# Attention biases as a ninth matmul in PSUM; projection and value groups copied out by ScalarE and summed on GpSimd

### What does this kernel compute?

```python
x = x + attn(layernorm(x))     # x: 16 x 2048 x 1024
x = x + ffn(layernorm(x))
def attn(h):                   # 16 heads of 64
    q, k, v = split((h @ w_in.T + b_in).reshape(b, l, 16, 192), 3)
    att = softmax(einsum('blhd,bmhd->blmh', q, k) / 8, axis=2)
    opt = einsum('blmh,blhd->blhd', att, v)   # m is summed over att alone
    return opt @ w_out.T + b_out
def ffn(h):                    # h_prev: h one row later, zeros first
    xr = mu_r * h + (1 - mu_r) * h_prev
    xk = mu_k * h + (1 - mu_k) * h_prev
    return sigmoid(xr @ W_r.T) * (square(relu(xk @ W_k.T)) @ W_v.T)
```

### Which lines change?

The biases of V and O are no longer added by GpSimd. They are split at the start into three bf16 parts that lie in three partitions, and a matmul with ones (3 x 128 by 3 x 512) opens each V and O group. Both halves of O are copied out by ScalarE and added to x on GpSimd (before: the first half so, the second half added by VectorE out of PSUM). For the FFN value groups of the first half, ScalarE copies the group out, and GpSimd makes gate times value, x plus value, and their sum (before: VectorE made (gate + 1) times value out of PSUM, GpSimd one sum). In the last window some norm and mix items move in the order, and VectorE keeps the last tile.

```diff
@@ last_block, last_stages
-    put(60, "vbias", 7, 3)
...
-        put(59 + 2 * lt, "norm", "ln2", 7, lt)
+        if lt < 2:
+            put(59 + 2 * lt, "norm", "ln2", 7, lt)
...
+    add(("norm", "ln2", 7, 2))
...
-    add(("mixr", 7, 2))
     add(("mixk", 7, 1))
...
     add(("mixr", 7, 1))
+    add(("mixr", 7, 2))
@@ tensor
+                if what in ("V", "O"):
+                    if g == gno[("V", 0, 0, 0)]:
+                        e.wait_ge(s_bias, 16)
+                        e.wait_ge(s_ini, 3)
+                    bc = (0 if what == "V" else 1024) + b * 512
+                    e.matmul(po, ones3[0:3, :], bias3[0:3, bc:bc + 512], start=True, stop=False)
...
-                    mm = e.matmul(po, lhs, rhs, start=(m == 0), stop=(m == 7))
+                    mm = e.matmul(po, lhs, rhs, start=(m == 0 and what not in ("V", "O")), stop=(m == 7))
@@ vector
                     if w < 7 or lt < 3:
-                        e.wait_ge(s_oa, 4 * w + lt + 1)
+                        e.wait_ge(s_oa, 8 * w + 2 * lt + 2)
...
-                if what == "O" and (b == 1 or (a == 7 and c == 3)):
+                if what == "O" and a == 7 and c == 3:
...
-                elif what == "G":
+                elif what == "G" and (b == 1 or a == 7):
@@ scalar
-                elif what == "O" and b == 0 and (a < 7 or c < 3):
+                elif what == "O" and (a < 7 or c < 3):
+                    k = 2 * c + b
...
-                        e.wait_ge(s_oa, 4 * a + c - 1)
+                        e.wait_ge(s_oa, 8 * a + k - 1)
                     e.wait_ge(s_grp, g + 1)
-                    e.activation(tb(c % 2), pacc[g % 2][:, :], AF.Copy).then_inc(BF[g % 2], 1)
+                    e.activation(tb(k % 2), pacc[g % 2][:, :], AF.Copy).then_inc(BF[g % 2], 1)
...
+                elif what == "G" and b == 0 and a < 7:
+                    n = 4 * a + c
+                    if n >= 2:
+                        e.wait_ge(s_gu, n - 1)
+                    e.wait_ge(s_grp, g + 1)
+                    e.activation(fvt(n % 2), pacc[g % 2][:, :], AF.Copy).then_inc(BF[g % 2], 1)
@@ gpsimd
-            elif kind == "xb":
-                ...
-                e.tensor_tensor(xr_[lt][:, :], xr_[lt][:, :], bo, op=OP.add).then_inc(s_xb, 1)
...
-                    e.tensor_tensor(tb(k % 4), tb(k % 4), bv[:, b * 512:(b + 1) * 512], op=OP.add).then_inc(s_vb, 1)
...
-                elif what == "O" and b == 0 and (a < 7 or c < 3):
-                    e.wait_ge(s_xb, 4 * a + c + 1)
+                elif what == "O" and (a < 7 or c < 3):
+                    if b == 0:
+                        e.wait_ge(s_x[x_cnt[("xload", a, c)][0]], 16 * x_cnt[("xload", a, c)][1])
                     e.wait_ge(*ev(g))
-                    xh = xr_[c][:, 0:512]
-                    e.tensor_tensor(xh, tb(c % 2), xh, op=OP.add).then_inc(s_oa, 1)
+                    xh = xr_[c][:, b * 512:(b + 1) * 512]
+                    e.tensor_tensor(xh, tb((2 * c + b) % 2), xh, op=OP.add).then_inc(s_oa, 1)
...
                 elif what == "G" and a < 7:
                     k = 4 * b + c
+                    e.wait_ge(*ev(gno[("R", a, b, c)]))
                     e.wait_ge(*ev(g))
                     xh = xr_[c][:, b * 512:(b + 1) * 512]
+                    if b == 0:
+                        n = 4 * a + c
+                        e.tensor_tensor(tr(k), tr(k), fvt(n % 2), op=OP.mult).then_inc(s_gm, 1)
+                        e.tensor_tensor(xh, xh, fvt(n % 2), op=OP.add).then_inc(s_gu, 1)
+                        e.wait_ge(s_gm, n + 1)
+                        e.wait_ge(s_gu, n + 1)
                     e.tensor_tensor(xh, tr(k), xh, op=OP.add).then_inc(s_fin, 1)
```

More of the change, by code:

```diff
@@ L102, in window_groups @@
             put(56 + lt, "xload", w, lt)
-            put(60 + lt, "xb", w, lt)
     else:
@@ L116, in last_block @@
         put((36, 38, 53)[lt], "vmul", 7, lt)
-    put(60, "vbias", 7, 3)
     for lt in range(4):
         put(50 + lt, "xload", 7, lt)
-        put(52 + lt if lt < 3 else 59, "xb", 7, lt)
     for lt in range(3):
@@ L350, in build_program @@
     wpk = nc.dram_tensor("wpk", [14, 128, 4096], F32, kind="ExternalInput")
-    cols_in = nc.dram_tensor("cols_in", [128, 32], F32, kind="ExternalInput")
+    cols_in = nc.dram_tensor("cols_in", [128, 48], F32, kind="ExternalInput")
     ident_in = nc.dram_tensor("ident_in", [128, 128], BF16, kind="ExternalInput")
-    rows_in = nc.dram_tensor("rows_in", [128, 2048], F32, kind="ExternalInput")
     out_tm = nc.dram_tensor("out_tm", [NSEQ, T, C], F32, kind="ExternalOutput")
@@ L356, in build_program @@
     wscr = nc.dram_tensor("wscr", [14, 128, 4096], BF16, kind="Internal")
+    bscr = nc.dram_tensor("bscr", [3, 2048], BF16, kind="Internal")
     ctx = ExitStack()
@@ L379, in build_program @@
     ident = sb("ident", 128, BF16)
-    rows = sb("rows", 2048, F32)
-    cols = sb("cols", 32, F32)
+    bias3 = sb("bias3", 2048, BF16)
+    ones3 = sb("ones3", 128, BF16)
+    bpart = sb("bpart", 3 * 16, BF16)
+    brest = sb("brest", 2 * 16, F32)
+    fv = sb("fv", 2 * 512, F32)
+    cols = sb("cols", 48, F32)
     bq8 = sb("bq8", 8, F32)
@@ L400, in build_program @@
     s_const = sem("cols_loaded")
-    s_bias = sem("rows_loaded")
+    s_bpart = sem("bias_part")
+    s_bst = sem("bias_stored")
+    s_bias = sem("bias_loaded")
     s_w0 = [sem("w_first%d" % i) for i in range(2)]
@@ L431, in build_program @@
     s_al = sem("alpha_step")
-    s_vb = sem("v_bias_added")
+    s_gm = sem("gated")
+    s_gu = sem("fv_added")
     s_vp = sem("opt_made")
     s_oa = sem("o_added")
-    s_xb = sem("bias_added")
     s_prev = sem("prev_made")
@@ L555, in mu3, with fvt @@
         return cols[:, o + 4 * hf:o + 4 * hf + 4].unsqueeze(2).to_broadcast([128, 4, 128])
-    bv = rows[:, 0:1024]
-    bo = rows[:, 1024:2048]
+    def fvt(i):
+        return fv[:, i * 512:(i + 1) * 512]
     @block.tensor
@@ L675, in _ @@
                     if w < 7 or lt < 3:
-                        e.wait_ge(s_oa, 4 * w + lt + 1)
+                        e.wait_ge(s_oa, 8 * w + 2 * lt + 2)
                     else:
                         e.wait_ge(*ev(gno[("O", w, 0, lt)]))
-                    e.wait_ge(*ev(gno[("O", w, 1, lt)]))
+                        e.wait_ge(*ev(gno[("O", w, 1, lt)]))
                     src = xr_[lt]
@@ L721, in _ @@
                 e.wait_ge(s_al, 22)
-                e.wait_ge(s_vb, 64)
                 for half in range(2):
+                    e.wait_ge(*ev(gno[("V", 7, half, 3)]))
                     if half == 0:
@@ L838, in _ @@
                     e.activation(tb(k % 4) if a < 7 else v7(k), pacc[g % 2][:, :], AF.Copy).then_inc(BF[g % 2], 1)
-                elif what == "O" and b == 0 and (a < 7 or c < 3):
-                    if c < 2 and a == 7:
+                elif what == "O" and (a < 7 or c < 3):
+                    k = 2 * c + b
+                    if k < 2 and a == 7:
                         e.wait_ge(s_fin, 56)
-                    elif c < 2:
+                    elif k < 2:
                         e.wait_ge(s_vp, 8 * (a + 1))
                     else:
-                        e.wait_ge(s_oa, 4 * a + c - 1)
+                        e.wait_ge(s_oa, 8 * a + k - 1)
                     e.wait_ge(s_grp, g + 1)
-                    e.activation(tb(c % 2), pacc[g % 2][:, :], AF.Copy).then_inc(BF[g % 2], 1)
+                    e.activation(tb(k % 2), pacc[g % 2][:, :], AF.Copy).then_inc(BF[g % 2], 1)
                 elif what == "F":
@@ L850, in _ @@
                     if k < 2:
-                        e.wait_ge(s_oa, 4 * (a + 1) if a < 7 else 31)
+                        e.wait_ge(s_oa, 8 * (a + 1) if a < 7 else 62)
                     else:
@@ L883, in _ @@
             kind = item[0]
+            if item == ("xl", 22):
+                e.memset(ones3[:, :], 1.0).then_inc(s_ini, 1)
+                rest = cols[:, 32:48]
+                for i in range(3):
+                    part = bpart[:, 16 * i:16 * (i + 1)]
+                    e.tensor_copy(part, rest).then_inc(s_bpart, 1)
+                    e.wait_ge(s_bpart, 2 * i + 1)
+                    if i < 2:
+                        left = brest[:, 16 * i:16 * (i + 1)]
+                        e.tensor_tensor(left, rest, part, op=OP.subtract).then_inc(s_bpart, 1)
+                        e.wait_ge(s_bpart, 2 * i + 2)
+                        rest = left
             if kind == "wload" and item[1] < 2:
@@ L910, in _ @@
                                 op0=OP.mult, op1=OP.mult).then_inc(s_rstd, 1)
-            elif kind == "xb":
+            elif kind == "vmul" and item[2] < 3:
                 _, w, lt = item
-                i, cnt = x_cnt[("xload", w, lt)]
-                e.wait_ge(s_x[i], 16 * cnt)
-                e.wait_ge(s_bias, 16)
-                e.tensor_tensor(xr_[lt][:, :], xr_[lt][:, :], bo, op=OP.add).then_inc(s_xb, 1)
-            elif kind in ("vmul", "vbias") and (kind == "vbias" or item[2] < 3):
-                _, w, lt = item
```

(29 more changed lines are left out.)

### What does the profiler show before the change?

One profiled execution on the slowest core, in us unless ns is written; L12 is line 12 of the kernel. 1 busy time (PEld: TensorE's weight loads), 2 busy tenths in 40 slices (PEclk: granted clock), 3 DMA queues, 4 the chain that ended last, 5 costly groups with the idle time before them and its releaser, 6 DMA issues.

```text
span 1576.2 us, 24749 instructions; the slowest of 8 cores (1567.9 to 1576.2 us)
## 1 busy us (share of the span) xinstructions
PE 1225.7 (78%) x5824; PEld 408.6 (26%) x5824; DVE 1417.1 (90%) x2397; ACT 1299.6 (82%) x1456; POOL 796.3 (51%) x843
## 2 busy tenths in 40 slices
PE   3676679869886898669888899749884798789648
PEld 2221223223222232213222233213321232223114
DVE  5699989889989899999989799989989999999974
ACT  5689989688889889889978799879987889899632
POOL 3111125393356725683353925684357725694672
PEclk9877989879999899869999999959987799999869
DMA  8999476577755344613652134413543134434432
GB/s 239 190 170 187 85 134 159 127 130 158 243 107 133 82 160 143 133 33 124 212 134 81 55 134 167 118 64 115 193 115 87 54 124 157 119 110 148 146 103 85
DMA packets 155818, 207.17 MB, mean 131 GB/s; under 512 B 122720, under 2 KB 122720, under 8 KB 142688
## 3 DMA queue, kind: packets, MB, share of 16 engines
q1 hardware_dynamic: 154144, 186.73, 39.9%
q0 software_dynamic: 1536, 18.88, 9.4%
HBM read 172.02 MB, written 37.75 MB: 133 GB/s over the span
## 4 chain that ended last, share of the span: by engine, by line
issue 37%; DVE 28%; PE 20%; POOL 8%; ACT 3%; DMA 3%; DVEq 1%; SPq 0%; POOLq 0%; ACTq 0%
PE pacc L641 14%; DVE srow L665 9%; DVE srow L661 8%; PE sg L579 5%; DVE tmp L765 2%; DVE x_ln L661 2%; ACT srow L784 2%; DVE st L683 2%; DVE st L684 2%; DMA wbuf<-wscr 1%; POOL x_r L1012 1%; DVE x_r L759 1%; POOL optT L1019 1%; POOL xrT L952 1%; POOL xkT L964 1%
## 5 line engine op out<-in xcount | busy, mean ns | idle before, releaser
L784 ACT ACTIVATE srow<-srow,nm 128x2048 f32<-128x2048 f32 x404 | 807.1, 2000 | 92.9 <-DVE srow L665 92.3
L579 PE MATMUL sg<-kb,qb 64*128 64x512 bf16 x2048 | 347.6, 419 | 256.9 <-DVE srow L665 101.2
L665 DVE TENSOR_SCALAR_CACHE_REDUCE srow<-sg,nm 128x1024 f32<-128x1024 f32 x404 | 507.3, 1280 | 30.7 <-PE sg L579 28.8
L661 DVE TENSOR_SCALAR_CACHE_REDUCE srow<-sg 128x1024 f32<-128x1024 f32 x404 | 485.2, 1220 | 18.6 <-PE sg L579 12.4
L784 ACT ACTIVATE x_ln<-x_ln,nm 128x2048 f32<-128x2048 f32 x108 | 216.4, 2003 | 67.4 <-DVE x_ln L665 67.4
L641 PE MATMUL pacc<-wbuf,optT 128*128 128x512 bf16 x928 | 236.8, 402 | 14.1 <-DMA wbuf<-wscr 13.2
L641 PE MATMUL pacc<-hT,wbuf 128*128 128x512 bf16 x768 | 195.7, 401 | 7.7 <-ACT kb L820 4.0
L579 PEld LDWEIGHTS sg<-kb,qb 64*128 64x128 bf16 x2048 | 65.5, 96 | 513.0 <-issue 513.0
L1024 POOL TENSOR_TENSOR x_r<-tmp,x_r 128x512 f32<-128x512 f32 x56 | 71.4, 1275 | 215.5 <-DVE tmp L765 215.5
L641 PE MATMUL pacc<-wbuf,hT 128*128 128x512 bf16 x576 | 148.9, 405 | 14.2 <-DMA hT<-opb 13.7
L665 DVE TENSOR_SCALAR_CACHE_REDUCE x_ln<-sg,nm 128x1024 f32<-128x1024 f32 x108 | 138.4, 1282 | 22.1 <-PE sg L579 21.1
(11 more groups left out here) (85 smaller groups left out, 1350.0 us busy)
## 6 DMA issues: line engine op xcount, KB each, us to landing
wbuf<-wscr SPq DMA_DIRECT2D x91, 1024.0 KB, 5.6
x_r<-x_in SPq DMA_DIRECT2D x50, 512.0 KB, 8.3
out_tm<-x_r SPq DMA_DIRECT2D x64, 256.0 KB, 2.4
wscr<-wpk POOLq DMA_DIRECT2D x14, 1024.0 KB, 12.7
hscr<-kb SPq DMA_DIRECT2D x24, 256.0 KB, 8.4
x_ln<-x_in SPq DMA_DIRECT2D x8, 512.0 KB, 14.4
srow<-x_in SPq DMA_DIRECT2D x6, 512.0 KB, 18.0
srow<-wscr SPq DMA_DIRECT2D x3, 1024.0 KB, 5.3
```

Of the source, the lines that this page charges most:

```text
L579: mm = e.matmul(sg[(2 * n + ab) % 3][:, h * 512:(h + 1) * 512], qb[r0:r0 + 64, qo:qo + 128], kb[r0:r0 + 64, ko + h * 512:ko + (h + 1) * 51 ...
L661: e.tensor_scalar(s_rows(r, 0), src, 1.0, BIG, op0=OP.mult, op1=OP.min, accum_out=col).then_inc(s_row, 1)
L665: e.tensor_scalar(s_rows(r, 1), src, 1.0, nm[:, (r % 4) * 2:(r % 4) * 2 + 1], op0=OP.mult, op1=OP.min, accum_out=col).then_inc(s_row, 1)
L784: e.activation(s_full(r), s_full(r), AF.Exp, bias=nm[:, (r % 4) * 2 + 1:(r % 4) * 2 + 2], scale=-1.0, accum_out=zb[:, zc:zc + 1]).then_inc ...
```

### How long did it take before?

| | us |
|---|---|
| time, median of 3 (lowest, highest) | 1579.29 (1575.59 to 1582.62) |
| profiled execution: its time | 1577.79 |
| profiled execution: span of the slowest core | 1576.2 |
| VectorE busy | 1417.1 (90%) |
| ScalarE busy | 1299.6 (82%) |
| TensorE busy | 1225.7 (78%) |
| GpSimd busy | 796.3 (51%) |

### What was predicted before the run?

The prediction took VectorE, busy 90% of the span, to set the pace where the change acts; 1579 + 40 (queue) - 10 (value groups) - 3 (end) gave about 1606 us, range 1585 to 1624.

### Did it help?

Slower: a run takes 2.2% more time than it did.

The changed kernel takes 1.0224 times as long as the kernel before (95% interval 1.0193 to 1.0255), some 35 us more. The profiled execution took 1614.97 us, its slowest core 1613.4 us. Runs in which the cores of one die had a lower granted clock are left out of every ratio; they pull the plain median of the four timed runs up to 1625.23 us.

The account below looks back on a forecast made before the run.

Parts of the forecast that it names:

- The step on the queue: GpSimd's sums before the second layer norm wait behind mixes: 10 us more in each of four windows, 40 us.
- The sums saved on VectorE are mostly spent in the chain: Output projection: the 21 us of sums taken off VectorE mostly go into copy, GpSimd sum, statistics (0.6 + 1.3 us).
- The 10 us for the value groups: FFN first-half value groups: of 19 us of products off VectorE some 10 are kept, as ScalarE copies in the same steps.
- The other side: VectorE's stall at the statistics is made good later, as GpSimd sets the FFN start: about 1555 us; chance of faster 0.1.
- the 3 us expected at the end: End of the kernel: a gain of 3 us, subtracted in the sum.

### Why was the prediction right?

**The main cause.** Moving the second-half sum of the output projection from VectorE to GpSimd made the kernel slower, because each engine works its list off in order and GpSimd's list has the row mix of the FFN (6.3 us a tile) ahead of two of those sums, on which VectorE's layer-norm statistics wait. With these sums alone put back on VectorE the kernel took 1570.42 us, 0.9950 of the kernel before, against 1.0224 for the whole change: the sums cost 43 us, more than the whole loss of 35, and the rest of the change together gained 8. With the mix alone moved behind the sums, from step 15 to 18, the kernel took 1.0028, and the total wait before the statistics fell from 57.8 to 19.1 us.

**The step on the queue was right in place and size.** The prediction read from the order of work and from one trace of the kernel before that, of the four row tiles of a window, the statistics of tile 2 would wait about 7 us for a mix and a sum, and those of tile 3 for one mix more, in the four windows with the early mix, and put that at 10 us a window, 40 us in all. (The terms it names for tile 3, a mix of 6.3 us and two sums of 1.27 us, make only 8.8 us, so over 1 us of its 10 has no source.) The changed kernel shows waits of 6.1 and 5.0 us for the two tiles in one such window, 12.4 to 13.1 us for all four tiles in each of the four, and only 2.3 us in each of the three windows where the mix comes later. Those four windows grew by 47.4 us together. Two runs with the mix moved from step 15 to 18 price the order on the queue at an estimated 39 us: 31 us came back with the mix moved in the changed kernel, while the same move cost the kernel before 8 us, because the FFN key groups then wait for the mix (4.41 us in the last window). In the changed kernel's trace ScalarE's copy is there at 1209.98, the sum on GpSimd starts only at 1215.50 as the mix ahead of it ends, and VectorE has been idle since 1210.8. The Trainium skill ("PSUM — Partial Sum Buffer", Engine vs sequencer instructions) calls the queues of ScalarE, VectorE and GpSimdE strict FIFO; the trace agrees.

**"The sums saved on VectorE are mostly spent in the chain" was right, and a little too kind.** The prediction gave the 21 us of sums no gain, since ScalarE's copy and GpSimd's sum (0.6 + 1.3 us) stand between the matmul and the statistics. With the mix out of the way VectorE still waited 0.77 us for them where it had added 0.69 us itself. In steps 10 to 18 of window 6 the kernel with the sums on VectorE needed 27.41 us, and the one with the sums on GpSimd and no mix ahead 28.33 us, though VectorE had 1.5 us less to do. Over windows 1 to 7 the difference in these steps is 3.4 us in the mean of eight cores.

**The 10 us for the value groups were right.** Of the 19 us of products about half was to be kept, since ScalarE has to copy in the same steps. Steps 42 to 50 became 1.6 us shorter (19.7 instead of 21.4) in five of the windows, and 11.2 us over all seven. A little went again behind them: steps 50 to 58 grew by 0.2 to 0.4 us in windows 2 to 6, whose cause is open, and by 2.4 us in window 1, where TensorE waited 2.0 us for the weights of a Q group. No run has the value groups alone, so this term rests on the trace.

**Left out: the ninth matmul and the weights of the output projection.** The prediction named the 128 short matmuls and gave them no time. Without them, and with the mix at step 18 in both, the kernel was about 11 us faster (0.9959 against 1.0028): with a V group in every step TensorE had no room left (busy 15.42 of 15.61 us in six such steps, which took 14.11 us without the short matmuls), and the steps with the V groups grew by 1.6 to 2.5 us a window in the mean of eight cores. On the other side, the kernel before waited 5.29, 3.73 and 4.17 us in windows 1, 2 and 4 for the weights of the output projection, the changed one 1.45, under 0.4 and 1.20 us. The trace shows the load of these weights issued later into its window in the kernel before (24.2 us after the start of window 1, against 22.7), behind transfers of V products on the same SyncE list, and GpSimd made a V product with its bias in 2.4 us there and in 1.04 us without. That this is why the load comes earlier was read from the two traces and not tried by itself. Nor do the two terms stand by themselves: without the short matmuls these weights were waited for again, 6.2 us in the three windows against 0.4 with them (the mix at step 18 in both), so part of the shorter wait comes only from the V groups taking longer, and the 11 us are what is left after it. The two terms, 11 us lost and about 10 gained, nearly cancel. The prediction had neither, so it is in part luck that its sum came within 0.5% of the ratio measured: 1606 predicted against 1.0224 times 1578.63, 1614 us.

**The other side did not come.** The prediction held it possible that VectorE's stall is made good later, because GpSimd and not VectorE sets when the FFN starts. In windows 3, 5 and 6 steps 30 to 38 took 20.5 to 21.3 us in the changed kernel and 20.7 to 21.2 before, so next to nothing of the stall was given back there; in window 7 they took 20.0 instead of 21.4.

**Of the 3 us expected at the end about 2 came, but not on the slowest core.** From the first score pass of the last step on, the kernel before took 72.5 to 73.0 us on its eight cores. The changed one took 70.7 to 70.9 on seven, and 73.1 on the slowest, which sets the time.

### What carries over to other kernels?

When work moves to an engine with idle time, look up what stands ahead of it in that engine's order at the moment it is needed: here an engine busy 47% of the span held up one busy 86%, and the position in the list cost an estimated 39 us where the work itself was worth 21 us. Shortening the busiest engine pays only where nothing else comes last in the same steps: 1.6 us per window came from the value groups, and none from the sums, whose 0.69 us became a wait of 0.77 us. A bias added by a matmul of three rows is a ninth matmul for its group and no cheaper than the other eight (0.32 us from its start to the next, against 0.22), and cost 11 us here where TensorE had no room in the step. And two changes in one stage need not add up: the longer V groups hid part of a wait for weights.

### What was not expected of the hardware?

The matmul with 3 contraction rows took 408 ns in the mean and one with 128 rows 406 ns, both 512 columns wide, and its weight load 91 ns against some 100. The page "TensorE: Matmul & The Clock Gate" of the Trainium skill (Why this matters for your kernels) says of small contractions that a single matmul of 32 rows takes the same time as one of 128; by these times the trace agrees, down to 3 rows. From start to start the short one held TensorE longer, 0.32 us in the median of 128 against 0.22 us between matmuls of full depth in one group; why is not shown.
